# Tokens of batch pairs 2 and 3 from three patch sums in place of four

### Which function is being tuned?

```python
# x: (8, 64, 128, 64) = (B, C, T, V); W: (64, 1152)
xp = jnp.pad(x, ((0, 0), (0, 0), (0, 8), (0, 0)), mode='edge')      # T: 128 -> 136
idx = jnp.arange(16)[:, None] * 8 + jnp.arange(16)[None, :]         # 16 patches of 16 steps, 8 apart
patches = jnp.transpose(xp[:, :, idx, :], (0, 4, 2, 3, 1))
xf = jnp.fft.rfft(patches, axis=-2, norm='ortho')
h = (concat([xf.real, xf.imag]) @ W.T).reshape(B, 1024, 64)         # tokens
...
h = _layernorm(h + _L0_attn_ref(h, Q, E))    # 8 heads, causal, no softmax
h = _layernorm(h + _L0_ffn_ref(h, ...))      # 8 experts, gates from the batch mean
```

### What was edited?

For the patches 2i and 2i + 1 with blocks b0, b1, b2 and L and H the matrices 0 to 7 and 8 to 15, the kernel before forms L b0 + H b1 and L b1 + H b2. The kernel after forms for pairs 2 and 3 the shared (L + H) b1, the even L (b0 - b1) and the odd H (b2 - b1), and adds the shared sum to both. Pairs 0 and 1 are as before. VectorE makes `a_sum` = L + H, the odd differences and half of the even ones (in place), and GpSimd the other half; ScalarE copies the shared sum from PSUM to `m_sb`; VectorE adds it to the two others into one half of the partitions of `s_t`, and GpSimd copies that to the other half. The loads of pairs 2 and 3 go in another order, the work on the experts' weights on GpSimd moves into attention group 2, state 2 and the token rows 2 and 3 move back by part of a group or one group, and the weights' staging tiles move to the region that the experts' tiles use later.

```diff
-NU = 2 * PAIRS
+PLAIN = 2
+NU = 2 * PLAIN
...
+            m_sb = sb("m_sb", [128, PAIRS - PLAIN, 2, GT], into=att)
...
+                a_sum = sb("a_sum", [128, STRIDE, D], into=prep)
...
+        SHARED = 2
+        def pair_bank(p):
+            return 4 if p == PLAIN else 6
+        def blocks(p, f, n):
+            return x_sb[:, p % 2, f, n, :]
+        even = [slice(0, 8, 2), slice(8, 16, 2)]
+        odd = [slice(1, 8, 2), slice(9, 16, 2)]
+        x_dif = x1_t[:, :, :].rearrange("p a t -> p (a t)").rearrange("p (f i q) -> p f i q", f=2, i=NPATCH // 2)
+        def pair_tokens(p, j, half, dst):
+            return s_t[ROWS[dst], 2 * p + j, :].rearrange("p (v n) -> p n v", n=NPATCH)[
+                :, 8 * half:8 * half + 8, :].rearrange("p (i e) v -> p e i v", e=2)
...
-                for h in range(2):
-                    for f in range(2):
-                        at = slice(CUTS[h], CUTS[h + 1])
-                        sp.dma_start(x_sb[:, p % 2, f, at, :], src[:, f, at, :]).then_inc(x_loaded[p % 2][h][f], 16)
+                for h, f in ((0, 0), (0, 1), (1, 0), (1, 1)) if p < PLAIN else ((0, 0), (1, 0), (0, 1), (1, 1)):
+                    at = slice(CUTS[h], CUTS[h + 1])
+                    sp.dma_start(x_sb[:, p % 2, f, at, :], src[:, f, at, :]).then_inc(x_loaded[p % 2][h][f], 16)
 
             sp.dma_start(w1_s[0:64, :, :], w1).then_inc(w1_loaded, 16)
...
-            sp.wait_ge(tok_mm, 2 * NU)
+            sp.wait_ge(even_mm, 2 * (PAIRS - PLAIN))
...
+            def even_differences(p):
+                for half in range(2):
+                    pool.wait_ge(odd_dif, 5 * (p - PLAIN) + (1, 2)[half])
+                    nc.gpsimd.tensor_tensor(blocks(p, 0, even[half]), blocks(p, 0, even[half]), blocks(p, 0, odd[half]),
+                                            ALU.subtract).then_inc(even_dif_pool, 1)
+                pool.wait_ge(even_dif_pool, 2 * (p - PLAIN) + 2)
+            def copy_tokens(p):
+                for j in range(2):
+                    for half in range(2):
+                        pool.wait_ge(t_add, 4 * (p - PLAIN) + 2 * j + half + 1)
+                        nc.gpsimd.tensor_copy(s_t[ROWS[1 - half], 2 * p + j, :].rearrange("p (v n) -> p v n", n=NPATCH)[
+                                                  :, :, 8 * half:8 * half + 8],
+                                              s_t[ROWS[half], 2 * p + j, :].rearrange("p (v n) -> p v n", n=NPATCH)[
+                                                  :, :, 8 * half:8 * half + 8]).then_inc(t_copy, 1)
+                        pool.wait_ge(t_copy, 4 * (p - PLAIN) + 2 * j + half + 1)
...
+            even_differences(2)
             add_states(0)
+            even_differences(3)
             add_states(1)
-            pool.wait_ge(w1_loaded, 16)
-            nc.gpsimd.tensor_copy(w1_s[64:128, :, :], w1_s[0:64, :, :]).then_inc(w1_dup, 1)
-            pool.wait_ge(w1_dup, 1)
-            pool.wait_ge(s2_rec, 1)
-            pool.wait_ge(bc_loaded, 48)
-            nc.gpsimd.tensor_tensor(s2_bc[:, :, :], s2_bc[:, :, :], g2_bc[:, :, :], ALU.mult).then_inc(s2_done, 1)
-            pool.wait_ge(tok_mm, 2 * NU)
+            copy_tokens(2)
+            pool.wait_ge(even_mm, 2 * (PAIRS - PLAIN))
             nc.gpsimd.memset(bb[:, :], 0.0).then_inc(fills, 1)
             nc.gpsimd.memset(bo2[:, :], 0.0).then_inc(fills, 1)
             nc.gpsimd.memset(gate[:, :, :], 0.0).then_inc(fills, 1)
             pool.wait_ge(fills, 6)
...
+            copy_tokens(3)
...
+            def expert_weights():
+                pool.wait_ge(w1_loaded, 16)
...
+                if m == 2:
+                    expert_weights()
...
+            def shared_sums(p):
+                for j in range(2):
+                    act.wait_ge(both_mm, 2 * (p - PLAIN) + j + 1)
+                    nc.scalar.activation(m_sb[:, p - PLAIN, j, :], bank[SHARED + j][:, 0:GT], ACT.Copy).then_inc(both_done, 1)
             tokens(0)
             tokens(1)
             tokens(2)
+            act.wait_ge(bc_loaded, 48)
+            act.wait_ge(fills, 2)
+            nc.scalar.activation(s2_bc[:, :, :], s2_bc[:, :, :], ACT.Sqrt, bias=eps_bn[:, :]).then_inc(s2_sqrt, 1)
             queries(0, 0)
             tokens(3)
             queries(0, 1)
-            act.wait_ge(bc_loaded, 48)
-            act.wait_ge(fills, 2)
-            nc.scalar.activation(s2_bc[:, :, :], s2_bc[:, :, :], ACT.Sqrt, bias=eps_bn[:, :]).then_inc(s2_sqrt, 1)
-            tokens(4)
+            shared_sums(2)
             act.wait_ge(par_done, 1)
             act.wait_ge(fills, 2)
             for n in range(2):
                 last = nc.scalar.activation(bn_tmp[:, n, :], par[:, 5 * n + 4, :], ACT.Sqrt, bias=eps_bn[:, :])
             last.then_inc(bn_sqrt, 1)
-            for u in range(5, NU):
-                tokens(u)
+            shared_sums(3)
...
+            def odd_differences(p, f):
+                done = 5 * (p - PLAIN)
+                if p > PLAIN:
+                    dve.wait_ge(odd_mm, p - PLAIN)
+                for half in range(2):
+                    n = 4 if half == 0 else 3
+                    dve.wait_ge(x_loaded[p % 2][half][f], 32)
+                    nc.vector.tensor_tensor(x_dif[:, f, 4 * half:4 * half + n, :],
+                                            blocks(p, f, slice(8 * half + 2, 8 * half + 2 * n + 1, 2)),
+                                            blocks(p, f, slice(8 * half + 1, 8 * half + 2 * n, 2)),
+                                            ALU.subtract).then_inc(odd_dif, 1)
+                if f == 1:
+                    end = blocks(p, 1, NPATCH - 1)[:, (STRIDE // 2 - 1) * V:]
+                    nc.vector.tensor_tensor(x_dif[:, :, NPATCH // 2 - 1, :].rearrange("p f (s v) -> p f s v", v=V),
+                                            end.unsqueeze(1).unsqueeze(1).broadcast_to((128, 2, STRIDE // 2, V)),
+                                            x_sb[:, p % 2, :, NPATCH - 1, :].rearrange("p f (s v) -> p f s v", v=V),
+                                            ALU.subtract).then_inc(odd_dif, 1)
+            def even_differences(p):
+                dve.wait_ge(odd_dif, 5 * (p - PLAIN) + 4)
+                for half in range(2):
+                    nc.vector.tensor_tensor(blocks(p, 1, even[half]), blocks(p, 1, even[half]), blocks(p, 1, odd[half]),
+                                            ALU.subtract).then_inc(even_dif_dve, 1)
+            def add_shared(p, j):
+                dve.wait_ge(even_mm, 2 * (p - PLAIN) + j + 1)
+                dve.wait_ge(both_done, 2 * (p - PLAIN) + j + 1)
+                for half in range(2):
+                    own = bank[pair_bank(p) + j][ROWS[half], :].rearrange("p (e i v) -> p e i v", e=2, v=V)
+                    both = m_sb[ROWS[half], p - PLAIN, j, :].rearrange("p (i v) -> p i v", v=V)
+                    nc.vector.tensor_tensor(pair_tokens(p, j, half, half), own, both.unsqueeze(1).broadcast_to((64, 2, 4, V)),
+                                            ALU.add).then_inc(t_add, 1)
...
+            def reciprocal_roots(half):
+                dve.wait_ge(s2_sqrt, 1)
+                at = slice(EP * half, EP * half + EP)
+                nc.vector.reciprocal(s2_bc[:, at, :], s2_bc[:, at, :]).then_inc(s2_rec, 1)
             tokens(0)
+            nc.vector.tensor_tensor(a_sum[:, :, :], a_w[:, 0:STRIDE, :], a_w[:, STRIDE:PATCH, :],
+                                    ALU.add).then_inc(a_sum_done, 1)
             tokens(1)
             tokens(2)
             token_rows(0)
+            reciprocal_roots(0)
+            odd_differences(2, 0)
             tokens(3)
-            tokens(4)
+            odd_differences(2, 1)
+            even_differences(2)
             states(0)
             token_rows(1)
             dve.wait_ge(par_mm, 1)
             nc.vector.tensor_copy(par[:, :, :].rearrange("p n e -> p (n e)"),
                                   bank[par_bank][:, 0:NPAR * EP]).then_inc(par_done, 1)
-            dve.wait_ge(s2_sqrt, 1)
-            nc.vector.reciprocal(s2_bc[:, :, :], s2_bc[:, :, :]).then_inc(s2_rec, 1)
-            tokens(5)
...
             states(1)
-            token_rows(2)
-            tokens(6)
+            odd_differences(3, 0)
+            odd_differences(3, 1)
+            even_differences(3)
+            add_shared(2, 0)
+            add_shared(2, 1)
+            norm_parameters()
             mask_scores(0, 0)
-            tokens(7)
+            add_shared(3, 0)
...
+                if m == 0:
+                    add_shared(3, 1)
+                if m == 1:
+                    states(2)
+                    token_rows(3)
...
...
                 if m == 0:
+                    token_rows(2)
                     output_weights()
+                    reciprocal_roots(1)
...
+            TAPS = list(itertools.product(range(2), range(STRIDE // 2)))
+            def both_patches(p):
+                pe.wait_ge(a_sum_done, 1)
+                if p == PLAIN:
```

(238 more changed lines are left out.)

3 lines of the change are left out of this document (1 added, 2 removed).

### Where does the old version spend its time?

The page is one execution under the profiler, slowest core; times in us unless marked ns, Lnnn a source line. Parts: engine busy times, 40 slices in busy tenths (PEclk is TensorE's granted clock), DMA queues, the critical chain, the costliest instruction groups (busy, mean ns, idle before and its releaser), DMA issues.

```text
span 318.8 us, 12313 instructions
## 1 busy us (share of the span) xinstructions
PE 311.4 (98%) x5397; PEld 244.1 (77%) x5397; DVE 209.1 (66%) x365; ACT 164.0 (51%) x299; POOL 57.3 (18%) x131
## 2 busy tenths in 40 slices
PE   8999999999999999999999999899999999999994
PEld 6688998876999888898878898697554655677752
DVE  2144338637576677666686677546898768787885
ACT  3044473345644564544544845455748658556731
POOL 0000002404222333221332212200401101100100
PEclk9999999999999999999999999999999999999998
DMA  7999992010000000000000004100000051110112
GB/s 283 377 365 411 368 415 102 3 36 2 4 2 2 5 2 2 6 2 2 2 4 2 4 2 118 22 2 2 2 2 0 3 144 59 34 35 2 35 35 66
DMA packets 7913, 23.64 MB, mean 74 GB/s; under 512 B 1525, under 2 KB 4125, under 8 KB 6837
## 3 DMA queue, kind: packets, MB, share of 16 engines
q1 hardware_dynamic: 6820, 21.72, 18.8%
q10 hardware_dynamic: 1040, 1.14, 1.1%
HBM read 20.73 MB, written 2.13 MB: 72 GB/s over the span
## 4 chain that ended last, share of the span: by engine, by line
PE 96%; DVE 2%; issue 1%; ACT 1%
PE bank L840 96%; DVE o_sb L591 1%; DVE o_ln L832 0%; ACT w_t L398 0%; ACT h L421 0%; PE bank L1308 0%; DVE warm L527 0%; DVE o_ln L780 0%; DVE y_sb L814 0%; ACT sqf L517 0%; DVE rstd L829 0%; ACT ex L426 0%; DVE var L824 0%; DVE rstd L775 0%; PE bank L1082 0%
## 5 line engine op out<-in xcount | busy, mean ns | idle before, releaser
L840 PE MATMUL bank<-x_sb,a_w 64*64 64x256 f32 (+1 forms) x1024 | 57.2, 371 | 0.0
L398 ACT ACTIVATE w_t<-bank 128x512 f32<-128x512 f32 x63 | 34.3, 595 | 43.1 <-PE bank L840 43.1
L840 PEld LDWEIGHTS bank<-x_sb,a_w 64*64 64x64 f32 x1024 | 46.7, 133 | 8.2 <-issue 0.3
L749 DVE SCALAR_TENSOR_TENSOR h2w<-bank,nb,w_bc 128x512 f32<-128x512 f32 x64 | 44.8, 745 | 7.9 <-PE bank L840 7.4
L591 DVE TENSOR_TENSOR o_sb<-bank,dup 128x512 f32<-128x512 f32 x64 | 41.1, 683 | 9.4 <-PE bank L840 9.1
L840 PE MATMUL bank<-h,w_s 64*64 64x512 f32 x256 | 39.0, 595 | 0.3 <-ACT h L421 0.3
L544 DVE COPY s_t<-bank 64x256 f32<-64x256 f32 x32 | 19.4, 606 | 29.9 <-PE bank L840 29.6
L373 ACT ACTIVATE s_t<-bank 64x256 f32<-64x256 f32 x32 | 19.8, 618 | 37.1 <-PE bank L840 36.8
L840 PE MATMUL bank<-x_t,w_s 64*64 64x512 f32 x256 | 38.3, 592 | 0.0
L285 POOL TENSOR_TENSOR g_sb<-g_sb,st_sb 128x64 f32<-128x64 f32 x60 | 19.2, 320 | 105.1 <-DVE st_sb L563 38.9
L421 ACT ACTIVATE h<-bank,scb 128x512 f32<-128x512 f32 x32 | 24.9, 777 | 25.2 <-PE bank L840 25.1
(11 more groups left out here) (119 smaller groups left out, 407.6 us busy)
## 6 DMA issues: line engine op xcount, KB each, us to landing
x_sb<-in_x SPq DMA_DIRECT2D x8, 1152.0 KB, 9.3
x_sb<-in_x SPq DMA_DIRECT2D x8, 896.0 KB, 14.3
w_bc<-w_dram SPq DMA_DIRECT2D x4, 512.0 KB, 6.9
result<-o_ln SPq DMA_DIRECT2D x7, 256.0 KB, 2.2
wg<-in_L_tok_W SPq DMA_DIRECT2D x1, 306.0 KB
e_nat<-in_L_attn_E ACTq DMA_DIRECT2D x2, 128.0 KB, 12.4
g_bc<-in_L_ffn_g ACTq DMA_DIRECT2D x1, 256.0 KB, 15.5
s_bc<-in_L_ffn_v ACTq DMA_DIRECT2D x1, 256.0 KB, 18.1
```

What stands on the lines that cost most here:

```text
L398: nc.scalar.activation(dst, bank[w_bank[j]][:, :].rearrange("p (k h t) -> p k h t", k=2, h=HP), ACT.Copy).then_inc(w_done, 1)
L749: nc.vector.scalar_tensor_tensor(h2w[:, n % 2, j, ep, :], bank[z2_bank(s, j)][:, :], nb2[:, ep:ep + 1], w_bc[:, ep, cols], ALU.max, ALU.mu ...
L840: return nc.tensor.matmul(o, lhs_t, rhs, start=start, stop=stop, skip_group_check=True)
```

### What were the times without the change?

| what | value |
|---|---|
| median of 3 runs (lowest to highest) | 323.06 us (320.99 to 324.06) |
| the profiled execution's own time | 320.71 us |
| its span in the trace | 318.8 us |
| busy: TensorE, VectorE, ScalarE, GpSimd | 311.4, 209.1, 164.0, 57.3 us |
| chain that ended last: TensorE, VectorE | 96%, 2% |
| busy of TensorE and VectorE between 70 and 80 us | 9.75 and 8.00 us |
| patch sums on TensorE | 8.3 to 67.1 us |

### Faster or slower?

The kernel now needs 1.8% more time.

| kernel | median | lowest to highest | ratio to before (95% interval) |
|---|---|---|---|
| before | 322.02 us (4 runs) | 320.85 to 324.06 | |
| after | 327.83 us (4 runs) | 327.33 to 328.48 | 1.0175 [1.0111, 1.0238] |

What follows compares the result with a forecast made beforehand. TensorE, busy for 98% of the span, was taken to set the time. Saving 7.3 us of matmuls less 1.6 us of exposed waits gave -5.7 us from 323.06: about 317.4 us, range 314.5 to 321.0.

Steps and rivals of the forecast that it cites:

- What TensorE saves: Patch sums of pairs 2 and 3: 128 large matmuls go (6.9 us) and the pads (0.4 us), 7.3 us in all.
- VectorE is free for pair 2's differences, which are done at 43 us: VectorE has room between 38 and 62 us; pair 2's odd differences come at about 43 us, just as TensorE asks.
- 1,024 columns cost 1.1 us on VectorE and 2.6 us on GpSimd, side by side: Prices of differences: 1,024 columns about 1.1 us on VectorE, about 2.6 us on GpSimd, the latter also in time.
- The strongest way to the other side: Strided differences at half speed beside TensorE and loads; sums wait 4 to 5 us per pair; about 326 us (slower: 0.05).
- 1.6 us exposed behind the sums: First two attention groups: one wait of about 1.2 us and a few tenths elsewhere, 1.6 us in all.
- the wait ahead of the first outputs: Behind the sums: last adds, half the root reciprocals and the third state expose one wait of about 1.2 us.
- the adds of the shared sums: VectorE gains about 5.2 us of adds, at 0.65 us a piece for 512 columns; the last adds are 1.3 us.
- has room: VectorE between 38 and 62 us: odd differences of pair 2 just in time, of pair 3 1 to 2 us early.

### Why was the prediction wrong?

Forecast were 5.7 us less, measured 5.8 us more. The main cause of the slowdown: the differences of x reach TensorE too late. In the kernel after, TensorE waits 3.9 us for those of batch pair 2 and 3.0 us for those of pair 3, loses another 3.7 us to a lower clock behind these waits, and 1.6 us to a late copy of queries. They are late because VectorE's queue was held up by a square root that the change had moved ahead, and the time then went back to that of the kernel before with this one move undone. With the batch-norm roots put back behind the token work the kernel took 322.15 us (ratio to before 0.9988), with all differences on VectorE 324.15 (1.0087), with both 320.79 (0.9998), and with both and the differences left out 316.06 (0.9861); the changed kernel took 327.83 (1.0175). Free of what lies ahead of it, TensorE's stretch from the last unit of patch sums made in the old way (30.11 us in the kernel after) to the first outputs of attention:

| kernel | stretch | against before |
|---|---|---|
| before | 50.04 us | |
| after | 58.07 us | +8.0 us |
| after, all differences on VectorE | 53.21 us | +3.2 us |
| after, roots put back | 49.25 us | -0.8 us |
| after, both edits | 50.00 us | 0.0 us |
| after, TensorE's waits filled with matmuls | 54.60 us | +4.6 us |
| both edits, differences left out | 44.94 us | -5.1 us |

These are single profiled executions. The edits' gains don't add up: alone they give 8.8 and 4.9 us, together 8.1.

- **What TensorE saves** (7.3 us): about right. A sum of 64 instructions took 3.65 to 3.7 us, there were 136 fewer, and once no differences were made the kernel was 4.8 us faster than before, with a wait of 1.1 us ahead of the first outputs left.
- **VectorE is free for pair 2's differences, which are done at 43 us**: wrong, and the first of the two failed steps. The change also moved ScalarE's square root of the batch-norm variances ahead of its token work, and half of VectorE's reciprocals of the roots ahead of the differences, and the root waits for three loads. The last and smallest, 4 KB, landed at 37.1 us, 22.6 us after its issue (in the profile before, too, where nothing waited for it). ScalarE waited 4.2 us, VectorE 5.7 us, TensorE 1.6 us for queries. The odd differences ended at 48.6 us. Putting the roots back gave 5.7 us by the medians, all of the loss.
- **1,024 columns cost 1.1 us on VectorE and 2.6 us on GpSimd, side by side**: each price held alone (1.1 to 1.3 us and 2.35 us), side by side it did not, and this is the second failed step. Beside a subtraction on GpSimd, VectorE's took 3.1 to 3.4 us: it stood still until GpSimd's instruction had ended and then took its 1.08 us. With GpSimd's share moved to VectorE no odd difference took over 1.34 us and no even one over 1.41, and the kernel was 3.7 us faster in spite of 4.8 us more work on VectorE. That gain holds only while the differences are late for the other reason: with the roots put back, the same move changed 322.15 to 320.79 us (ratios 0.9988 and 0.9998, which can't be told apart), as it traded a wait of 3.2 us for pair 3's differences for waits of 1.8 us for the parameters and 2.4 us for the first mask. The Trainium skill, "SBUF — State Buffer", section "SBUF: two separate sides", states this: of a VectorE operation with two SBUF inputs and a GpSimd operation that reads SBUF, the one that starts first has the shared port pair for the whole instruction and "the other fully blocks". The trace agrees: in two places VectorE's subtraction ended 1.08 us behind GpSimd's, the 1.08 us that one alone takes to the start of the next. It agrees also in that VectorE's copies out of PSUM were not held up beside GpSimd's subtraction (2.42 us for four, against 2.46 alone).
- **The clock** was not priced at all. Behind its waits TensorE's granted clock averaged 0.81 and 0.83 over 10 us; it was at 0.50, the lower of its two levels (1.2 GHz), for about 6.8 and 3.4 us. The two sums that read the odd differences took 5.7 and 5.4 us and not 3.7. With matmuls in the waits the clock stayed at 1.00, both took 3.7 us, and the kernel was 2.2 us faster by the medians, 3.5 us by the stretch above. The Trainium skill, "TensorE: Matmul & The Clock Gate", section "What's actually happening", calls the throttled state the default, which activity lifts; the trace agrees as far as it goes, in that filling the waits kept the clock up. How long TensorE waits does not settle it: with all differences on VectorE a wait of 1.9 us was enough (0.83 over 10 us), with the roots put back one of 3.2 us left the clock at 1.00.
- **The strongest way to the other side** was named as differences at half speed because TensorE and the loads use the same memory, with about 326 us: close in time by luck, wrong in mechanism. With TensorE and the loads as they were and GpSimd's share gone, no difference took over 1.41 us.
- **1.6 us exposed behind the sums**: the wait ahead of the first outputs was 1.09 us, forecast as 1.2. But the adds of the shared sums were under-priced: 1.05 us each and not 0.65 (4.19 us for four), probably because they write tokens with a stride of 16 elements, as the copies that they replace did (0.61 us for 256 columns, where a copy to neighbouring elements took 0.42); no run tried the add without the stride. With the collision and the late roots gone, VectorE was 97 to 100% busy from 50 to 80 us, and TensorE waited for it 5.7 us in all. That VectorE "has room" between 38 and 62 us was the deeper error: the change trades 7.3 us of TensorE for work that fills VectorE where TensorE hangs on it.

The other order of the loads of x was not tried by itself. It was not what was waited for: pair 2's first difference started right behind the reciprocals, and pair 3's at 56 us, when the loads had ended (DMA share 0.02 from 50 to 60 us).

### What carries over to other kernels?

Before work goes from a full engine to a half-empty one, add up the helper's work in the stretch where it is needed, not over the span, and read its queue in order for waits that are moved ahead of it; a small load at the end of a queue can be the last of it to land (here 4 KB after 22.6 us, behind loads of 256 KB that took 15 and 18 us). Don't split an operation on two SBUF tensors between VectorE and GpSimd and count on both at once; nor expect a gain from giving it all to VectorE where VectorE is full. Undo each suspect by itself as well as all together: here one of them alone took the whole loss away. Price a wait of TensorE of some microseconds with its clock, too, and leaving the new work out altogether is a cheap run that tells a wrong saving from a late helper.

### What did the runs show of the hardware?

- Two-input SBUF operations of VectorE and GpSimd excluded each other to the instruction, small ones too: GpSimd's adds of 64 columns went from 0.38 to 1.04 us apiece (1.51 and 4.16 us for four), as each waited for a whole subtraction. GpSimd's copies, with one input, waited as well: two of 256 columns took 2.08 us between VectorE's subtractions with both edits, and 0.85 us otherwise.
- The eight warm-up matmuls ahead of the first tokens took 2.0 us in some profiled executions and 3.7 to 3.8 us in others (6.40 to 8.33 us before, 7.07 to 10.72 us with the roots put back), and everything behind them moved by 2.4 us. The 25 runs of the kernel before also lie in two groups, 19 from 319.3 to 321.9 us and six from 322.8 to 323.5; that this is the same thing is not shown. So two profiles are compared by stretches between landmarks, and not by where things stand from the start; why it differs was not looked into.
